# Where the weights of fifteen projections are loaded, in a chain of sixteen stages

## The diff under test

`project` is split. `project_setup` allocates the tiles of weights and biases and lists the loads; `project` takes such a setup as `pre`, and issues no load then. As `beside` it takes the setup of a later projection, and issues that one's loads in its own block, as `norm` does. Fifteen projections in stages 0, 2, 4, 6, 8 and 14 get their loads from the norm or the projection ahead of them; where a function without that parameter stands between (pointwise, add_tile), the loads are issued one function earlier still. Their tiles live until the stage ends. The numbers of their loads, weights and biases together, in the order of the stages: 2, 1 (stage 0), 2, 2, 2 (stage 2), 2, 4, 2 (stage 4), 4, 4 (stage 6), 6, 8, 5 (stage 8), 3, 2 (stage 14).

```diff
+def project_setup(nc, ctx, name, outs):
+    nk = len(outs[0]["w"])
+    weights = ctx.enter_context(nc.sbuf_tensor(f"{name}_weights", [128, len(outs), nk, 128], F32))
+    bias = ctx.enter_context(nc.sbuf_tensor(f"{name}_bias", [128, len(outs)], F32))
+    s = semaphores(nc, name + "_pre", "loads")
+    loads = []
...
+    def load(sp):
+        with nc.allow_non_contiguous_dma("biases, one value per partition"):
+            for to, source in loads:
+                sp.dma_start(to, source).then_inc(s.loads, 16)
...
-def project(nc, name, src, outs):
+def project(nc, name, src, outs, pre=None, beside=None):
...
+        here = project_setup(nc, ctx, name, outs) if pre is None else pre
...
-        @block.sync
-        def _(sp):
-            with nc.allow_non_contiguous_dma("biases, one value per partition"):
-                for to, source in loads:
-                    sp.dma_start(to, source).then_inc(s.loads, 16)
+        if pre is None or beside is not None:
+            @block.sync
+            def _(sp):
+                if pre is None:
+                    here.load(sp)
+                if beside is not None:
+                    beside.load(sp)
 
         @block.tensor
         def _(pe):
-            pe.wait_ge(s.loads, 16 * len(loads))
+            pe.wait_ge(here.s.loads, 16 * len(loads))
...
+                    norm(nc, con, f"nb{n}", [xn], [dict(dst=[h], eps=1e-5, gain=p["ln_attn_g"], shift=p["ln_attn_b"])],
+                         beside=first)
+                    project(nc, f"p{n}", [h], qkv, pre=first)
                     pooled_mix(nc, f"m{n}", u[0], u[1], u[2], xn)
...
+                    norm(nc, con, f"nc{n}", [xn], [dict(dst=[h], eps=1e-5, gain=p["ln_boom_g"], shift=p["ln_boom_b"])],
+                         beside=second)
+                    project(nc, f"pb{n}", [h], grown, pre=second, beside=third)
                     add_tile(nc, f"r{n}", x, xn)
...
+                    project(nc, f"pu{n}", u, xs, pre=third)
```

More of the change, by code:

```diff
@@ L1338, in attention, with consts @@
     release(nc, s)
-def project(nc, name, src, outs):
+ProjectSetup = namedtuple("ProjectSetup", "weights bias s loads load consts")
+def project_setup(nc, ctx, name, outs):
[4 more added lines that the diff above has]
+    loads = []
+    for n, o in enumerate(outs):
+        rows = o["w"][0].shape[-1]
+        for k in range(nk):
+            loads.append((weights[0:o["w"][k].shape[0], n, k, 0:rows], o["w"][k]))
+        if o.get("bias") is not None:
+            loads.append((bias[0:rows, n:n + 1], column(o["bias"])))
+    def load(sp):
+        with nc.allow_non_contiguous_dma("biases, one value per partition"):
+            for to, source in loads:
+                sp.dma_start(to, source).then_inc(s.loads, 16)
+    def consts(pool):
+        pass
+    return ProjectSetup(weights, bias, s, loads, load, consts)
+def project(nc, name, src, outs, pre=None, beside=None):
     n_out, nk = len(outs), len(src)
@@ L1347, in project @@
     with ExitStack() as ctx:
-        def sb(n, shape):
-            return ctx.enter_context(nc.sbuf_tensor(f"{name}_{n}", shape, F32))
         out_ps = ctx.enter_context(nc.psum_tensor(f"{name}_ps", [128, slots, TB], F32))
[L1352 to L1356, removed]
-            o["rows"] = o["w"][0].shape[-1]
[L1358 to L1362, removed]
-        block = ctx.enter_context(nc.Block())
-        @block.sync
-        def _(sp):
-            with nc.allow_non_contiguous_dma("biases, one value per partition"):
-                for to, source in loads:
-                    sp.dma_start(to, source).then_inc(s.loads, 16)
+        here = project_setup(nc, ctx, name, outs) if pre is None else pre
+        weights, bias, loads = here.weights, here.bias, here.loads
+        for o in outs:
+            o["rows"] = o["w"][0].shape[-1]
+        s = semaphores(nc, name, "product taken")
+        block = ctx.enter_context(nc.Block())
+        if pre is None or beside is not None:
[5 more added lines that the diff above has]
+                    beside.load(sp)
         @block.tensor
         def _(pe):
-            pe.wait_ge(s.loads, 16 * len(loads))
+            pe.wait_ge(here.s.loads, 16 * len(loads))
             with pe.Fori(0, BATCH) as b:
@@ L1389, in take @@
             engine.sem_inc(s.taken, slots)
-            engine.wait_ge(s.loads, 16 * len(loads))
+            engine.wait_ge(here.s.loads, 16 * len(loads))
             with engine.Fori(0, BATCH) as b:
@@ L1418, in project @@
     release(nc, s)
+    release(nc, here.s)
 def causal_conv(nc, name, tiles, weight, shift):
@@ L2892, in program @@
                     se1, se = tile("se1", 32), tile("se")
-                    project(nc, f"p1{n}", [o], [dict(dst=se1, func=ACT.Silu, w=[p["w_se1"]], bias=p["b_se1"])])
-                    project(nc, f"p2{n}", [se1], [dict(dst=se, func=ACT.Sigmoid, w=[p["w_se2"]], bias=p["b_se2"])])
+                    wide = [dict(dst=se, func=ACT.Sigmoid, w=[p["w_se2"]], bias=p["b_se2"])]
+                    last = [dict(dst=se, func=ACT.Silu, w=[p["w_out"]])]
+                    second, third = (project_setup(nc, inner, f"{m}{n}", outs) for m, outs in (("p2", wide), ("po", last)))
+                    project(nc, f"p1{n}", [o], [dict(dst=se1, func=ACT.Silu, w=[p["w_se1"]], bias=p["b_se1"])], beside=second)
+                    project(nc, f"p2{n}", [se1], wide, pre=second, beside=third)
                     pointwise(nc, f"e{n}", [(o, o, se, ALU.mult)])
-                    project(nc, f"po{n}", [o], [dict(dst=se, func=ACT.Silu, w=[p["w_out"]])])
+                    project(nc, f"po{n}", [o], last, pre=third)
                     add_tile(nc, f"r{n}", x, se)
@@ L2899, in program @@
                 p = sub_params(a, "L0_attn_b_")
-                norm(nc, con, f"n{n}", [x], [dict(dst=[xn], eps=1e-5)])
                 with ExitStack() as inner:
@@ L2904, in program @@
                     cut = lambda m: [p["W_in"][:, 128 * m:128 * m + 128]]
-                    project(nc, f"p{n}", [xn], [dict(dst=u[m], func=ACT.Silu, w=cut(m)) for m in range(2)])
-                    project(nc, f"pz{n}", [xn], [dict(dst=z[m], func=ACT.Sigmoid, w=cut(2 + m)) for m in range(2)])
+                    us = [dict(dst=u[m], func=ACT.Silu, w=cut(m)) for m in range(2)]
+                    zs = [dict(dst=z[m], func=ACT.Sigmoid, w=cut(2 + m)) for m in range(2)]
+                    xs = [dict(dst=x, add=True, w=[p["W_out"][128 * m:128 * m + 128, :] for m in range(2)])]
+                    first, second, third = (project_setup(nc, inner, f"{m}{n}", outs)
+                                            for m, outs in (("p", us), ("pz", zs), ("po", xs)))
+                    norm(nc, con, f"n{n}", [x], [dict(dst=[xn], eps=1e-5)], beside=first)
+                    project(nc, f"p{n}", [xn], us, pre=first, beside=second)
+                    project(nc, f"pz{n}", [xn], zs, pre=second)
                     pointwise(nc, f"e{n}", [(u[m], u[m], z[m], ALU.mult) for m in range(2)])
                     shared_scan(nc, f"s{n}", u, z, p["W_A"], p["W_B"], p["W_C"])
-                    norm(nc, con, f"nb{n}", u, [dict(dst=u, eps=1.1920929e-07, gain=p["norm_w"])], center=False)
-                    project(nc, f"po{n}", u, [dict(dst=x, add=True, w=[p["W_out"][128 * m:128 * m + 128, :]
-                                                                        for m in range(2)])])
+                    norm(nc, con, f"nb{n}", u, [dict(dst=u, eps=1.1920929e-07, gain=p["norm_w"])], center=False, beside=third)
+                    project(nc, f"po{n}", u, xs, pre=third)
             if n == 4:
@@ L2916, in program @@
                     xc, dl, u = ([tile(f"{m}{r}") for r in range(2)] for m in ("xc", "dl", "u"))
-                    norm(nc, con, f"n{n}", [x], [twice([u[0]], gain=p["norm_w"]), dict(dst=[xn], eps=1e-5)])
                     half = lambda m: slice(128 * m, 128 * m + 128)
-                    project(nc, f"p{n}", [u[0]], [dict(dst=xc[m], w=[p["in_w"][:, half(m)]]) for m in range(2)])
+                    ins = [dict(dst=xc[m], w=[p["in_w"][:, half(m)]]) for m in range(2)]
+                    deltas = [dict(dst=dl[m], w=[p["wd2"][:, half(m)]], bias=p["wd2_b"][half(m)]) for m in range(2)]
+                    skips = [dict(dst=xc[m], func=ACT.Silu, w=[p["skip_w"][:, half(m)]]) for m in range(2)]
+                    first, second, third = (project_setup(nc, inner, f"{m}{n}", outs)
+                                            for m, outs in (("p", ins), ("pe", deltas), ("ps", skips)))
+                    norm(nc, con, f"n{n}", [x], [twice([u[0]], gain=p["norm_w"]), dict(dst=[xn], eps=1e-5)], beside=first)
+                    project(nc, f"p{n}", [u[0]], ins, pre=first)
                     causal_conv(nc, f"c{n}", xc, p["conv_w"], p["conv_b"])
-                    project(nc, f"pd{n}", xc, [dict(dst=u[0], w=[p["wd1"][half(m), :] for m in range(2)])])
```

(46 more changed lines are left out.)

## The program it belongs to

```python
h = _ln(x, ln_boom_g, ln_boom_b)
h = jax.nn.gelu(jnp.einsum('bsd,ed->bse', h, Wb) + bb, approximate=False)
h = jnp.einsum('bse,de->bsd', h, Wu) + bu
return x + h
```

## Baseline

| what | value |
|---|---|
| time before, median of 3 runs | 8757.01 us (8748.76 to 8759.6) |
| the profiled execution, its own time | 8755.64 us |
| its span | 8753.9 us |
| TensorE matmul, busy | 7379.0 us (84%) |
| VectorE, busy | 5697.6 us (65%) |
| ScalarE, busy | 4427.0 us (51%) |
| mean busy share of the main DMA queue, of 16 engines | 13.5% |

### One profiled run, no edit

The page is one execution under the profiler, slowest core; times in us unless marked ns, Lnnn a source line. Parts: engine busy times, 40 slices in busy tenths (PEclk is TensorE's granted clock), DMA queues, the critical chain, the costliest instruction groups (busy, mean ns, idle before and its releaser), DMA issues. The chain is left out here.

```text
span 8753.9 us, 109130 instructions
## 1 busy us (share of the span) xinstructions
PE 7379.0 (84%) x38548; PEld 3089.9 (35%) x38548; DVE 5697.6 (65%) x8970; ACT 4427.0 (51%) x5608; POOL 440.2 (5%) x889
## 2 busy tenths in 40 slices
PE   5666999898699989949979595979998799899799
PEld 4442222343422224426634242422223333343344
DVE  6765999443499954429965453669996677654755
ACT  7883777534367763343333333337774356533032
POOL 0000000000100000001100000010000111100000
PEclk7786999999899999959989797979999799999999
DMA  0001000110100001001212020230001200021633
GB/s 11 1 1 46 17 19 12 39 39 21 36 23 20 16 30 39 30 7 66 70 40 63 24 64 4 67 65 20 19 9 57 75 20 22 21 95 62 162 88 96
DMA packets 279051, 353.86 MB, mean 40 GB/s; under 512 B 116032, under 2 KB 150976, under 8 KB 277248
## 3 DMA queue, kind: packets, MB, share of 16 engines
q1 hardware_dynamic: 278544, 347.24, 13.5%
HBM read 313.52 MB, written 31.98 MB: 39 GB/s over the span
## 5 line engine op out<-in xcount | busy, mean ns | idle before, releaser
L1254 DVE TENSOR_REDUCE a_halves<-a_ring 128x1 f32<-128x512 f32 (+3 forms) x3840 | 2316.6, 656 | 290.7 <-PE a_ring L1090 189.1
L1238 ACT ACTIVATE a_prob<-a_s_ps 128x1024 f32<-128x1024 f32 (+3 forms) x1920 | 1801.5, 980 | 674.7 <-PE a_s_ps L1127 669.7
L1090 PE MATMUL a_ring<-a_ks,a_qs 51*128 51x512 bf16 (+3 forms) x3840 | 1239.5, 384 | 103.3 <-DVE a_halves L1254 57.4
L519 ACT ACTIVATE m_gated<-m_gate_ps,m_ba 128x512 f32<-128x512 f32 x896 | 615.1, 687 | 1189.7 <-PE m_gate_ps L452 1139.6
L472 PE MATMUL m_out_ps<-m_hid,m_wd 128*128 128x512 f32 x2048 | 1039.6, 596 | 0.0
L1143 PE MATMUL a_o_ps<-a_prob,v 128*9 128x512 f32 (+3 forms) x7680 | 973.2, 589 | 2.9 <-ACT a_prob L1238 1.4
L1127 PE MATMUL a_s_ps<-a_qs,a_ks 51*128 51x512 bf16 (+3 forms) x3840 | 811.5, 375 | 106.2 <-ACT a_prob L1238 77.4
L1090 PEld LDWEIGHTS a_ring<-a_ks,a_qs 51*128 51x128 bf16 x3840 | 297.8, 94 | 1089.0 <-DVE a_halves L1254 885.8
L660 DVE TENSOR_TENSOR m_hid<-m_gated,m_wide 128x512 f32<-128x512 f32 x512 | 354.6, 693 | 497.6 <-PE m_out_ps L472 488.0
L647 DVE SCALAR_TENSOR_TENSOR m_hid<-m_up_ps,m_bb,m_gated 128x512 f32<-128x512 f32 x384 | 288.2, 751 | 483.8 <-PE m_up_ps L457 403.6
L457 PE MATMUL m_up_ps<-xn,m_wb 128*128 128x512 f32 x1024 | 527.1, 596 | 24.6 <-DVE m_hid L647 24.6
(11 more groups left out here) (463 smaller groups left out, 9271.9 us busy)
## 6 DMA issues: line engine op xcount, KB each, us to landing
m_wide<-m_in_dram SPq DMA_DIRECT2D x768, 128.0 KB, 2.9
m_wide<-m_in_dram SPq DMA_DIRECT2D x256, 256.0 KB, 3.2
s_cn<-c_rows SPq DMA_DIRECT2D x64, 512.0 KB, 3.6
heads<-i_part SPq DMA_DIRECT2D x192, 128.0 KB, 1.7
a_qs<-heads SPq DMA_DIRECT2D x768, 32.0 KB
a_ks<-heads SPq DMA_DIRECT2D x768, 32.0 KB
l_vs<-l_v_rows SPq DMA_DIRECT2D x64, 256.0 KB
l_gs<-l_g_rows SPq DMA_DIRECT2D x64, 256.0 KB, 8.0
```

The costliest lines, as they stand in the source:

```text
L519: nc.scalar.activation(gated[0:part, u % (2 if glu else HELD), :], gate_ps[0:part, u % 2, :], ACT.Silu if glu else ACT.Relu, bias=bias).th ...
L1090: mm = nc.tensor.matmul(ring[:, (use + i) % 3, 0:keys], qs[rows, g, pair, q * 128:(q + 1) * 128], ks[rows, g, pair, kh * TB:kh * TB + keys ...
L1238: nc.scalar.activation(prob[:, step % 4, 2 * pair:2 * pair + 2, off:TB], s_ps[:, use % 2, :, off:TB], ACT.Exp, scale=SCALE).then_inc(s.s_r ...
L1254: V.reduce_max(halves[:, q // 4, j * 4 + q % 4, kh:kh + 1], ring[:, use % 3, 0:keys], AX.X).then_inc(s.ring_read, 1)
```

## A guess before measuring

Load waits at function seams were taken to lie on the path that sets the end; removing 15 gives 15 x 1.7 + 49 x 0.5 = 50 us, taken as 52 for somewhat longer stretches: 8705 us, range 8686 to 8728.

## Measured

New time over old: 0.9969, so close to no change.

| | before | changed |
|---|---|---|
| median | 8758.81 us (20 runs, 8744.14 to 8768.05) | 8731.4 us (20 runs, 8719.47 to 8740.38) |
| ratio, 95% interval | | 0.9969 [0.9962, 0.9976] |
| span of the profiled execution | 8753.9 us | 8732.0 us |
| loads of the main queue | 278544 packets, 347.24 MB | 278544 packets, 347.24 MB |

The change makes the kernel 27 us faster (8758.81 - 8731.4), where 52 were forecast. 8731.4 us lies above the range of 8686 to 8728. One of the 18 runs of the kernel before that stand beside the last two experiments took 21456.28 us at a granted clock of 0.404; it is in no ratio, and without it their median is 8756.28 us.

A forecast was written before the change was run, and what follows sets the result against it.

The forecast's parts named there:

- the barriers stay: At the seams between functions: the change leaves the barriers, as well as slow first products and ScalarE's table loads.
- the whole stretch from first issue to first product should go: At 15 projections: the wait from the queue's first load issue to TensorE's first product vanishes, 50 us together.
- the plain seam: Where a function needs no load: after the pooled mix, the norm's first product (5388.16) is level with the first issue (5388.14).
- the floor: What remains without load waits, read at a norm's start: first product at 5388.16, queue's first issue at 5388.14.
- bare waiting: Ahead of a projection with two loads: TensorE only waits from first issue (2122.71) to first product (2125.41), 2.7 us.
- The line for the loads: Per projection with L loads: 1.7 + 0.5 L us, through two loads at 2.7 us and eight at 5.7 us.
- The issue of the loads in the function ahead: In norms or projections ahead: issuing, at most 8 x 0.47 = 3.8 us, hides behind work of 15 us and more.
- The strongest other way: At projection seams, hidden engine needs and moved SBUF tiles cancel the gain: 8760 us; within 0.2% 0.08, slower 0.03.

The follow-up runs named there:

- the last two experiments: Second release alone added to the kernel before: 8777.9 us; changed kernel with one release instead of two only at the second projection of stage 4: 8734.92 us.
- both kernels in which 20 or 14 of the added barriers were gone: Changed kernel with each projection's two releases merged: 8698.42 us; changed kernel with setups' semaphores held to the end of the stage: 8699.28 us.

## Afterwards

### Why the prediction was wrong, and where it was right

**The main cause: the change added a barrier behind every projection, and the prediction said that the barriers stay.** The forecast was 52 us faster, the measured gain 27.4. The new `project` gives back its own semaphores in one release and those of its setup in a second, and each release is a barrier of all engines: 109 instead of 89, 0.40 us apart where one follows another. With the two merged, and the loads as early as in the changed kernel, the kernel took 8698.42 us, 0.9940 [0.9927, 0.9953] of the kernel before, where the changed kernel beside it took 8743.02. That is 59 us faster than the kernel before (8757.2) by the medians and 41 to 64 us by the interval, which takes in the 52 us forecast. Part of it is luck with the clock: 13.7 us come from one projection that ran at the lower clock in the kernel before as well, a gain that no term of the forecast stood for. Put alone into the kernel before, with no load moved, the second release made it 21.5 us slower, 8777.9 us. The missing 25 us (52 - 27.4) lie between the two costs of the second release that these runs show, 21.5 and 44.6 us. The diff has the line, the last one of `project`, and the sum had no term for it.

**How much of it is the barrier itself.** In the changed trace the seams in front of functions that are not projections grew from 60.1 to 70.1 us, which is 10 us taken back. Merging the releases gave back 5.8 us of seams and waits in the trace. The seams in front of other functions stayed at 65.7 us even so, with the barriers back at 89: what remains there is clears of semaphores, of which there were 89 before, 141 in the changed kernel and 151 with one release, at 0.15 us each. The prediction had no term for them either. By these prices the second barriers take 20 x 0.40 = 8 us, the 32 clears that aren't theirs 32 x 0.15 = 5 us, and a set-up of TensorE that the forecast counted as waiting 6 us (below): an estimate of 19 us, where the waits and seams of the trace fall 20 us short of the forecast (52 - 31.7; the 31.7 are 41.7 gained in waits less the 10.0). Another 13.7 us came from one projection of stage 4, whose 32 matmuls ran at a granted clock of 1.00 (2.4 GHz) with one release and of 0.50 (1.2 GHz) with two. What sets that clock is not settled: one release at the seam right in front of it cut the wait from 2.00 to 1.22 us and left the clock at 0.51, and the clock was up in both kernels in which 20 or 14 of the added barriers were gone. The Trainium skill, in TensorE: Matmul & The Clock Gate, Part 1 under "What's actually happening", says that the gate's windows run freely and do not start anew with the kernel, so that the point of transition depends on where the work falls in them. These traces agree as far as they go: the clock fell 0.6 us before the first product of this projection in the kernel before (at 3808.83, the product at 3809.42), 2.3 us after it in one trace of the changed kernel (3800.46, 3798.12) and 0.3 us before it in the other (3804.98, 3805.27), and not at all with one release. By that, a barrier that moves all later work by 0.4 us can move whole stretches from one clock to the other; that it does so on the whole for the worse was not shown.

**The step "the whole stretch from first issue to first product should go" was mis-sized.** The bare waits for loads were there, and they went: 14 of the waits ahead of moved projections fell from 59.8 to 21.1 us together, and the first two projections of stage 0 gained 3.0, 41.7 us in all. A full removal down to the 0.7 us of the plain seam would have taken 50 us from the 14 alone (59.8 - 14 x 0.7). What stayed, 1.2 to 2.0 us each, is that seam, then about 0.5 us of TensorE's own start (the loop's registers and the waits in it, from 2123.75 to 2124.24 at the first projection of stage 2), then, where a projection stands in front, the new barrier, and the added clears. The forecast took the floor from the start of a norm, whose first weight load comes within 0.02 us of the queue's first issue. A norm has no loop at its head, so it doesn't show a price that a projection has. In the kernel before that price stood behind the wait for the loads and not beside it (at the same projection the loop's first sequencer instruction at 2125.00, the first load of weights at 2125.41), so the 2.7 us that the prediction called bare waiting held 0.41 us that no earlier load could remove. At fifteen places that is some 6 us of its 50 (15 x 0.41, an estimate).

**The line for the loads was right as a measure of the stretch.** It took 1.7 + 0.5 L us for a projection with L loads. Drawn through the two ends measured, it gave 50 us for 49 loads. For the 14 projections the line gives 47.8 us (14 x 1.7 + 48 x 0.5), and the trace before has 50.0 above the plain seam. It holds at single places too: with stage 14 alone put back, the two waits with three and two loads grew by 4.5 us together, where the line gives 3.2 + 2.7 = 5.9, less the 0.5 us of TensorE's start each, 4.9.

**The issue of the loads in the function ahead cost nothing seen.** The norms that carry them in stage 8 took 25.0 us before and after (the eight loads of the next one: 27.0 before, 26.4 after). The prediction was right there.

**The strongest other way** was forecast as other needs of the engines at the seams, and a time of 8760 us. Hardly anything was hidden: TensorE's set-up stood behind the wait for the loads and takes as long now as before, 0.4 us. Tiles moved in SBUF showed no effect: the gated linear attention, 8.4 us longer in the first changed trace, was 198.8 us long in a second trace of the same program and 200.2 us with stage 14 put back, against 203.5 before, and 212.0 with the second release alone and no load moved. `mean_gate` went from 34.6 to 39.4 us because TensorE's clock rose later in it (granted 0.92 before, 0.78 changed); it was 39.4 us long as well when only the second release was added, so the moved loads are not needed for it, and 37.4 us with the loads moved and one release, so the second barriers aren't either.

**What stays open.** The gain of the unchanged changed kernel was 27 us on one occasion and 14 us on the other, 0.9969 and 0.9987, with intervals that don't meet. With one release against two, some 25 us of the 44.6 are placed neither in seams nor in the one projection.

### What to carry to other kernels

When a setup is split from a function so that its loads can start earlier, look at what is given back at the end as much as at what is loaded at the start: one more release with a barrier on each of 20 calls cost 21.5 us here by itself, half of the 41.7 us of waits that the early loads removed. Merge the releases, or read the counts of barrier and clear instructions in the profile before and after. And take the floor of a wait that will be removed from a function with the same head: what stands behind the wait for loads (loop set-up, waits in the loop) stays when the wait goes, and belongs to no gain.

### What the runs showed of the hardware that was not expected

- One projection with 64 rows and 32 matmuls took 28.5 us or 14.8 us from its first product to its end, by the granted clock alone (0.50 or 1.00), in kernels that differ in nothing inside it.
- 20 more barriers of all engines, 8 us by their distance in the trace, moved the median by 21.5 us without the early loads and by 44.6 us with them (13.7 us of the trace's difference in the latter are one projection's clock).
- Each further clear of a range of semaphores in a release lengthened the seam by 0.15 us, with the number of barriers unchanged.
- The same program, traced twice, took 211.9 and 198.8 us in the gated linear attention, a function that is fed by loads from DRAM (VectorE's waits for them 55.7 and 41.2 us), with nearly equal spans of the whole, 8732.0 and 8729.8 us.
